# A third PSUM bank for the attention step, a full-width projection buffer, and FFN weights loaded by two queues into four buffers

### What is the reference?

```python
def attn(x):                       # called on layernorm(x)
    q, k, v = split(x @ w_qkv.T)   # to (b, head, d, n)
    q, k = relu(q), relu(k)
    z = 1.0 / (einsum('bhd,bhdn->bhn', k.sum(-1), q) + eps)
    context = einsum('bhdn,bhen->bhde', v, k)
    out = einsum('bhde,bhen->bhdn', context, q) * z[:, :, None, :]
    return out @ w_proj.T + b_proj

def ffn(x):                        # called on layernorm(x)
    return relu(x @ w1 + b1) @ w2 + b2

x = x + attn(layernorm(x))
x = x + ffn(layernorm(x))
```

### Which lines change?

Four things change in the second phase. The attention step takes its PSUM banks from two rings of three, (0, 1, 4) and (2, 3, 5), where it had rings of two; banks 4 and 5 are also those of the layer-norm broadcast, which now waits for the last attention readers. `projtmp` has 8 slots where it had 2. VectorE does all 8 steps of pass2 and then all 8 of x1, where it alternated. w2t has 4 buffers where it had 3, and its odd slabs are issued by GpSimd instead of SyncE, ahead of GpSimd's casts of the same turn.

```diff
-NW2BUF = 3
+NW2BUF = 4
...
-            projtmp = SBB("projtmp", [128, 2, NB_B], F32)
+            projtmp = SBB("projtmp", [128, CK, NB_B], F32)
...
-                        if bb == 0 and d == 0:
-                            WG(nc.sync, s_w2pc, 16 * CK)
-                        WG(nc.sync, s_mmf2, 8 * bb + d - NW2BUF + 1)
-                        kw = 8 * bb + d
-                        s_w2[kw % NW2BUF].inc(nc.sync.dma_start(
-                            w2t[:, kw % NW2BUF, :, :],
+                        eng = nc.sync if d % 2 == 0 else nc.gpsimd
+                        if bb == 0 and d <= 1:
+                            WG(eng, s_w2pc, 16 * CK)
+                        WG(eng, s_mmf2, 8 * bb + d - 3)
+                        s_w2[d % 4].inc(eng.dma_start(
+                            w2t[:, d % 4, :, :],
                             w2bf.ap()[d * 128:(d + 1) * 128, :, :]), 16)
...
+                    ABANK = (0, 1, 4)
+                    ZBANK = (2, 3, 5)
+
                     def emit_attn(p):
+                        pa = ABANK[p % 3]
...
+                        elif p == 2:
+                            WG(nc.tensor, s_lnx2, 8 * (b - 1))
                         else:
-                            WG(nc.tensor, s_aev, 8 * b + p - 1)
-                        s_mmattn.inc(nc.tensor.matmul(PB[p % 2][:, 0:NB], ctxt[:, p, :],
+                            WG(nc.tensor, s_aev, 8 * b + p - 2)
+                        s_mmattn.inc(nc.tensor.matmul(PB[pa][:, 0:NB], ctxt[:, p, :],
                                                       qb[:, b % 2, p, :], start=True, stop=True))
...
                     def emit_zbc(p):
+                        pz = ZBANK[p % 3]
...
+                        elif p == 2:
+                            WG(nc.tensor, s_lnx2, 8 * (b - 1))
                         else:
-                            WG(nc.tensor, s_qz, 8 * b + p - 1)
-                        nc.tensor.matmul(PB[2 + p % 2][:, 0:NB], zsel_sb[:, p, :],
+                            WG(nc.tensor, s_qz, 8 * b + p - 2)
+                        nc.tensor.matmul(PB[pz][:, 0:NB], zsel_sb[:, p, :],
                                          zhi[:, :], start=True, stop=False)
...
                 def emit_bcast2(bb):
                     WG(nc.tensor, s_rhl2, bb + 1)
                     WG(nc.tensor, s_lnx2, 8 * bb)
+                    if bb + 1 < NBB:
+                        WG(nc.tensor, s_aev, 8 * (bb + 1) + 6)
+                        WG(nc.tensor, s_qz, 8 * (bb + 1) + 6)
...
-                        if j <= 1:
-                            WG(nc.scalar, s_x1, 8 * (b - 1) + 7 + j)
-                        else:
-                            WG(nc.scalar, s_x1, 8 * b + j - 1)
-                        s_pev.inc(nc.scalar.activation(projtmp[:, j % 2, :],
+                        WG(nc.scalar, s_x1, 8 * (b - 1) + j + 1)
+                        s_pev.inc(nc.scalar.activation(projtmp[:, j, :],
                                                        PB[6 + j % 2][:, 0:NB], AF.Copy))
...
                     for k in range(CK):
                         emit_pass2(bb, k)
+                    for k in range(CK):
                         emit_x1(b, k)
...
-                        kw = 8 * bb + d
-                        WG(nc.tensor, s_w2[kw % NW2BUF], 16 * (kw // NW2BUF + 1))
+                        WG(nc.tensor, s_w2[d % 4], 16 * (2 * bb + d // 4 + 1))
                         WG(nc.tensor, s_oev, 8 * bb + d - 1)
```

More of the change, by code:

```diff
@@ L537, in emit_zbc @@
                             WG(nc.tensor, s_oev, 8 * (b - 2) + 8)
-                        else:
-                            WG(nc.tensor, s_qz, 8 * b + p - 1)
-                        nc.tensor.matmul(PB[2 + p % 2][:, 0:NB], zsel_sb[:, p, :],
+                        elif p == 2:
+                            WG(nc.tensor, s_lnx2, 8 * (b - 1))
+                        else:
+                            WG(nc.tensor, s_qz, 8 * b + p - 2)
+                        nc.tensor.matmul(PB[pz][:, 0:NB], zsel_sb[:, p, :],
                                          zhi[:, :], start=True, stop=False)
-                        s_mmzbc.inc(nc.tensor.matmul(PB[2 + p % 2][:, 0:NB], zsel_sb[:, p, :],
+                        s_mmzbc.inc(nc.tensor.matmul(PB[pz][:, 0:NB], zsel_sb[:, p, :],
                                                      zlo[:, :], start=False, stop=True))
@@ L551, in build_nc @@
                         WG(nc.scalar, s_mmzbc, 8 * b + p + 1)
-                        s_qz.inc(nc.scalar.activation(zbcs[:, p, :], PB[2 + p % 2][:, 0:NB],
-                                                      AF.Copy))
+                        s_qz.inc(nc.scalar.activation(zbcs[:, p, :],
+                                                      PB[ZBANK[p % 3]][:, 0:NB], AF.Copy))
                         WG(nc.vector, s_mmattn, 8 * b + p + 1)
@@ L558, in build_nc @@
                         s_aev.inc(nc.vector.tensor_tensor(
-                            attnT[:, p, :], PB[p % 2][:, 0:NB], zbcs[:, p, :], ALU.mult))
+                            attnT[:, p, :], PB[ABANK[p % 3]][:, 0:NB], zbcs[:, p, :], ALU.mult))
                     if b >= 1:
@@ L625, in emit_x1 @@
                     s_x1.inc(nc.vector.scalar_tensor_tensor(
-                        x1[:, b2 % 2, k, :], projtmp[:, k % 2, :], bprojc[:, k:k + 1],
+                        x1[:, b2 % 2, k, :], projtmp[:, k, :], bprojc[:, k:k + 1],
                         x1[:, b2 % 2, k, :], ALU.add, ALU.add))
@@ L685, in build_nc @@
                             f2_mm = nc.tensor.matmul(PB[2 + d % 2][:, 0:NB],
-                                                     w2t[:, kw % NW2BUF, w, :],
+                                                     w2t[:, d % 4, w, :],
                                                      hT[:, w, :],
```

### What does the profiler show before the change?

One profiled execution on the slowest core, in us unless ns is written; L12 is line 12 of the kernel. 1 busy time (PEld: TensorE's weight loads), 2 busy tenths in 40 slices (PEclk: granted clock), 3 DMA queues, 4 the chain that ended last, 5 costly groups with the idle time before them and its releaser, 6 DMA issues.

```text
span 2046.7 us, 32175 instructions; the slowest of 8 cores (2032.0 to 2046.7 us)
## 1 busy us (share of the span) xinstructions
PE 1651.0 (81%) x11968; PEld 1134.9 (55%) x12000; DVE 588.6 (29%) x1295; ACT 487.1 (24%) x1033; POOL 84.5 (4%) x154
## 2 busy tenths in 40 slices
PE   0002799999994898998989989899898998989878
PEld 0000343444442485776857768577686776866757
DVE  0001532233312614234142341423414234142220
ACT  0000232333331223131231312313123131231311
POOL 1000000000000100000000000000000000000000
PEclk9999898999997698998989989899898998989989
DMA  9997221211002123515235152351523515235043
GB/s 153 166 122 92 43 41 41 42 42 42 21 21 62 73 104 114 179 61 194 104 114 176 60 197 104 114 181 50 203 104 114 179 53 201 104 114 186 31 176 124
DMA packets 90006, 220.23 MB, mean 108 GB/s; under 512 B 4592, under 2 KB 70128, under 8 KB 72192
## 3 DMA queue, kind: packets, MB, share of 16 engines
q1 hardware_dynamic: 78000, 184.59, 26.0%
q0 software_dynamic: 11856, 33.59, 11.7%
HBM read 226.58 MB, written 33.55 MB: 127 GB/s over the span
## 4 chain that ended last, share of the span: by engine, by line
PE 54%; DVE 6%; issue 5%; ACT 1%; DMA 1%; DVEq 0%; ACTq 0%; SPq 0%
PE PB L660 23%; PE PB L685 21%; PE PB L593 3%; DVE tmp L613 3%; PE PB L540 1%; PE PB L527 1%; PE PB L542 1%; DVE ln L616 1%; PE PB L454 1%; DVE x L625 1%; DMA w2t<-w2bf 1%; PE PB L504 1%; DMA qb<-qsc 1%; ACT zbcs L552 1%; DVE attnT L558 1%
## 5 line engine op out<-in xcount | busy, mean ns | idle before, releaser
L660 PE MATMUL PB<-ln,w_sb 128*128 128x256 bf16 x4096 | 477.9, 281 | 57.2 <-DVE ln L616 56.7
L660 PEld LDWEIGHTS PB<-ln,w_sb 128*128 128x128 bf16 x4096 | 380.1, 100 | 155.2 <-issue 62.4
L685 PE MATMUL PB<-hT,w2t 128*128 128x256 bf16 x4096 | 450.8, 273 | 4.7 <-ACT hT L670 2.2
L685 PEld LDWEIGHTS PB<-hT,w2t 128*128 128x128 bf16 x4096 | 399.0, 98 | 56.5 <-issue 10.5
L670 ACT ACTIVATE hT<-PB,b1c_sb 128x256 bf16<-128x256 f32 x512 | 242.4, 474 | 286.0 <-PE PB L660 285.5
L332 PE MATMUL PAkv<-wqkv_sb,lnx 128*128 128x512 bf16 x1008 | 223.9, 382 | 0.8
L693 DVE SCALAR_TENSOR_TENSOR outb<-PB,b2c_sb,x 128x256 f32<-128x256 f32 x128 | 61.8, 483 | 413.2 <-PE PB L685 413.2
L593 PE MATMUL PB<-attnT,wproj_sb 128*128 128x256 bf16 x1024 | 164.1, 333 | 19.6 <-DVE attnT L558 14.9
L234 PE MATMUL PAst<-xa,ones 128*1 128x512 bf16 x64 | 18.5, 440 | 189.6 <-DMA xa<-xT 189.6
L332 PEld LDWEIGHTS PAkv<-wqkv_sb,lnx 128*128 128x128 bf16 x1024 | 100.2, 98 | 127.1 <-issue 9.3
L593 PEld LDWEIGHTS PB<-attnT,wproj_sb 128*128 128x128 bf16 x1024 | 115.8, 118 | 66.2 <-issue 34.2
(11 more groups left out here) (91 smaller groups left out, 955.1 us busy)
## 6 DMA issues: line engine op xcount, KB each, us to landing
w2t<-w2bf SPq DMA_DIRECT2D x128, 1024.0 KB, 6.2
x<-xT SPq DMA_DIRECT2D x16, 1024.0 KB, 10.3
outT<-outb SPq DMA_DIRECT2D x16, 1024.0 KB, 5.4
w_sb<-w POOLq DMA_DIRECT2D x1, 8192.0 KB, 91.8
w2bf<-w2r POOLq DMA_DIRECT2D x8, 1024.0 KB, 142.9
xa<-xT POOLq DMA_DIRECT2D x8, 1024.0 KB, 9.6
qsc<-qout SPq DMA_DIRECT2D x64, 128.0 KB, 1.9
qb<-qsc SPq DMA_DIRECT2D x16, 512.0 KB, 11.5
```

The lines of the kernel that those rows point to most:

```text
L660: f1_mm = nc.tensor.matmul(PB[w % 2][:, 0:NB], w1_sb[:, c, w * 128:(w + 1) * 128], ln2[:, c, :], start=(c == 0), stop=(c == CK - 1))
L685: f2_mm = nc.tensor.matmul(PB[2 + d % 2][:, 0:NB], w2t[:, kw % NW2BUF, w, :], hT[:, w, :], start=(w == 0), stop=(w == WK - 1))
```

### How long did it take before?

| what | before |
|---|---|
| three runs, us | 2046.08, 2194.32, 2240.27 (median 2194.32) |
| profiled execution, us | 2047.77, span of its slowest core 2046.7 |
| spans of the 8 cores, us | 2032.0 to 2046.7 |
| TensorE busy with matmuls | 1651.0 us, 81% of the span |
| VectorE, ScalarE, GpSimd busy | 588.6, 487.1, 84.5 us |
| FFN1 matmuls (L660), busy and idle before | 477.9 and 57.2 us |
| FFN2 matmuls (L685), busy and idle before | 450.8 and 4.7 us |
| 1 MB loads of w2t, SyncE queue, issue to landing | 6.2 us (median of 128) |
| 1 MB loads of xa, GpSimd queue, issue to landing | 9.6 us (median of 8) |

### What was predicted before the run?

TensorE was taken to bound the second phase, with two stops a turn. 15 turns of 2.1 us (pass2 1.3, attention 0.8) took 32 us off 2047.8, about 2015; 2010 was taken because of the clock, range 1955 to 2055.

### Faster or slower?

The kernel now needs 2.5% less time.

| | before | after |
|---|---|---|
| median of all runs, us | 2048.39 (10 runs) | 1997.0 (10 runs) |
| ratio, 95% interval | | 0.9751 (0.974 to 0.9761) |
| profiled execution, us | 2047.77 | 1996.93 |
| granted clock of its 8 cores | 0.916 to 0.923 | 0.934 to 0.937 |

In some executions the cores of a die show a lower clock and take longer; those are left out of every ratio but not of the medians, and two of the first three runs of before, with their median of 2194.32, were of that kind.

What follows compares the result with a forecast made beforehand.

Steps and rivals of the forecast that it cites:

- a bit of clock: Whole kernel: the sum gave about 2015 us, and the forecast took 2010 because of the clock.
- the two places: TensorE's stops in each second-phase turn: about 3.5 us before FFN1, about 2.9 us inside the attention; the change acts on both.
- Pass2, 1.3 us a turn: Pass2 ahead of FFN1: 9.7 us with x1 in between, about 8.4 us alone as 16 chained operations.
- The wider buffer "earns nothing of its own": Wider projtmp: the projection finishes earlier, but TensorE only waits longer for pass2, so no gain of its own.
- The attention, 0.8 us a turn: Attention: the third bank lets one more step run ahead of ScalarE's first copy of z, gaining one step, 0.8 us.
- The clock staying up, "one chance in five": Attention and first projection outputs: a shorter stop keeps the clock up, 4 us more a turn, about 1955 us; one in five.
- FFN1: the step that failed: Stop before FFN1: with wider projtmp TensorE only waits longer for pass2; no gain was counted for FFN1 itself.
- The 3.5 us that the forecast read for this stop: TensorE's stop before FFN1, waiting for the last step of pass2: about 3.5 us in each turn.
- The way to slower, late slabs of w2: FFN2: odd w2 slabs issued by GpSimd land too late, two a turn costing 75 us, about 2085; slower by over 2%: 0.11.

### Why the time fell by 51 us, and what the prediction had right and wrong

**Main cause.** The second phase goes through a loop, and a turn of it is attention, projection, FFN1, FFN2 and the sums of a layer norm on TensorE; 15 turns do all of these. VectorE now does the eight steps of the second layer norm (pass2) in one piece ahead of the eight additions of the projection (x1), and FFN1, which waits for the last step, can start sooner. With this order and the 8 slots of `projtmp` alone, the kernel took 2009.87 us against 2049.48 (ratio 0.9805): 40 of the 51 us. About half of that is pass2 itself, 21.4 us in 15 turns; 15.5 us is FFN1, which ran at TensorE's full clock in more turns. The second cause is the third PSUM bank of the attention: alone it gave 2034.57 us (0.9929). The w2 buffers and queues gave nothing (1.0017, interval 0.9996 to 1.0038). The product of the three ratios is 0.9752, and the whole change has 0.9751. What lies inside them does not add up in the same way:

| us in 15 turns against before | order and slots alone | banks alone | w2 alone | whole change |
|---|---|---|---|---|
| attention | -1.5 | -14.8 | -0.4 | -16.6 |
| projection outputs and broadcast | -0.3 | -1.8 | -0.1 | -4.4 |
| pass2 | -21.4 | 0.0 | +3.6 | -21.5 |
| FFN1 | -15.5 | +0.8 | -0.2 | -6.3 |
| FFN2 | +0.3 | +0.5 | -1.6 | -1.6 |
| sum of 15 turns | -38.4 | -15.3 | +1.5 | -50.6 |

**The forecast.** It said 2010 us, from a sum of 32 us (15 turns of 2.1 us, that is about 2015) and a bit of clock; measured were 1997.0, inside its range of 1955 to 2055. The direction, the two places and their order of size were right, though it gave a gain within 2% a higher chance (0.47) than the one over 2% that came (0.42). The sum was too small by 19 us of the 51 in 15 turns: FFN1 gave 6.3 us and the projection with the broadcast 4.5, for which it had no term; the attention gave 4.6, pass2 2.0 and FFN2 1.6 more than forecast. Most of this goes with TensorE's clock, which the sum left out; the 5 us that it took off for the clock were a weight on a chance, and that they bring the forecast nearer is luck.

**Pass2, 1.3 us a turn: right.** It was read as a chain of 16 dependent operations of 0.53 us in place of one with x1 in between. Measured: 10.01 to 8.58 us, 1.44 us a turn, the same alone and in the whole change. In the chain after, `tmp` starts at 1273.97, its `ln` at 1274.49, the next `tmp` at 1275.02, 1.05 us for a step; in the chain before, x1 stands between two steps, and one takes 1.26 us (start us, us, what):

```profile
1298.28 0.43 DVE tmp L613
...
1299.14 0.14 DVE x L625
...
1299.54 0.42 DVE tmp L613
```

**The wider buffer "earns nothing of its own": true of time, and misleading.** The slots are what the order stands on. With the order kept and two slots put back the kernel took 2077.99 us, 81 more than after: TensorE waited 99.8 us for copies of the projection, which waited for slots that x1 frees only behind pass2, and in the turn looked at half of the projection ran between pass2 and FFN1 (32 matmuls, 5.4 us). The slots alone were not tried.

**The attention, 0.8 us a turn: the term that was too small.** The reason was right: one step more runs ahead of ScalarE's first copy. Measured was 1.11 us (100.0 to 83.4 us in 15 turns). The starts of the context matmuls in one turn after, from its chain of waits (start us, us, what), show what was missed:

```profile
1265.46 0.27 PE PB L533
...
1266.05 0.21 PE PB L533
...
1266.70 0.33 PE PB L533
...
1267.56 0.32 PE PB L533
```

The steps are 0.59, 0.65 and 0.86 us apart: the clock of this turn fell at 1266.33, after the first and inside the second. Over all turns the clock records show it fall 1.67 us after the first copy of z (the median of 120 turns), where it had been 0.92 us, and stay low for 6.8 us in 84 turns, where before it was 13.7 us in 67 and 10.2 in 33. The prediction took one step of 0.8 us, close to one at the low clock (0.86), and none for the steps that now come before the fall.

**The clock staying up, "one chance in five", 4 us a turn: it came in part.** The clock fell later and stayed low for less time, but it fell: two projection outputs still took 3.40 us a turn (3.49 before). When 20 matmuls on constants filled the rest of that stop (2.3 us a turn), the kernel took 1979.01 us, 17.3 us less in 15 turns than after, and the clock was still low for 3.4 us or more in 103 of 120 turns. So that stop is a cause of the low clock and not the only one, and the price named for it, 60 us, was not reached even then.

The Trainium skill's page "TensorE: Matmul & The Clock Gate" (section "What's actually happening") says that a gate with two states follows how busy the array has been. The traces agree: the clock records of the eight profiled runs hold only 0.5 and 1.0, and with the stop filled the fall, where it came, was 4.7 us after the first copy of z in place of 1.67.

**FFN1: the step that failed.** The prediction held that the wider buffer only makes TensorE wait longer ahead of FFN1, and gave FFN1 itself no term. In the kernel before nearly every turn had a stop of about 3.1 us there, and then some 3.4 us of half clock at FFN1's head: 30.91 us on average. (The 3.5 us that the forecast read for this stop average in one of 8.7 us.) The windows of one turn before, pass2 and then the head of FFN1, show it; the columns are window and length (us), busy us of PE, PEld, DVE, ACT and POOL with their instructions, granted clock, DMA share and GB/s:

```profile
1298.30:1308.20 9.90, 5.79 (x48) 4.09 (x46) 9.07 (x24) 2.30 (x6) 0.00 (x0) 0.99 0.17 70
1308.20:1318.00 9.80, 9.77 (x76) 7.61 (x77) 4.33 (x9) 3.89 (x9) 4.40 (x8) 0.84 0.01 2
```

Where the stop was about 1 to 2 us long, FFN1 took 29.3 us, in 35 turns of after and 80 turns with the order alone; where it was over 2.9 us, 30.9 to 31.0 us, in 85 and 39 turns. Over all eight traces, no FFN1 behind a stop of at most 1.9 us, or behind none, had any low clock (382 turns), and 559 of the 578 behind a longer one had; the other 19, with stops of 2.4 to 3.3 us, show that the length does not settle it alone.

What sets the stop is where the projection ends. In the kernel before each of its later outputs waits for a copy, and the copies wait for x1 (51.1 us from 700 to 2000 us), so the last output ends about 3 us ahead of FFN1 in turns with a shorter and a longer low clock alike (3.2 us at 10.2, 3.1 at 13.7). Its last output and FFN1's first matmuls in the same turn (idle time and releaser in brackets):

```profile
1303.99 1.03 PE L593 MATMUL PB<-attnT,wproj_sb 128*128 128x256 bf16 x8 [0.22 <-ACT projtmp L603]
1308.23 1.01 PE L660 MATMUL PB<-ln,w_sb 128*128 128x256 bf16 x4 [3.20 <-DVE ln L616]
```

With the 8 slots it runs freely, and its clock decides: of the 81 turns with the order alone in which the clock was low for 13.7 us or more, 80 had a short stop, and of the 39 others none. That is where the 15.5 us came from. In the whole change it is the same, 35 of 36 turns and none of 84; but there the banks shorten the low clock to 6.8 us in those 84 (alone they raise such turns from 7 to 48), the projection ends sooner, the stop is 3.4 us again, and only 6.3 us of FFN1's gain is left. What the banks win in the attention is partly paid in FFN1.

That the stop is the cause was shown by taking it away: with 18 matmuls on constants ahead of FFN1, FFN1 took 29.34 us on average and had no low clock in any of 120 turns, 17.3 us less in 15 turns; with the two slots put back, where the late projection leaves no stop, it took 29.36. With the 18 matmuls the time stayed at 1994.37 us, since the low clock of attention and projection lasted 13.7 us in 112 turns (in after 6.8 us in 84) and the earlier stretches took 17.4 us more. The length goes with the moment of the fall: in after all 84 stretches of 6.8 us began 1.48 us or more after the first copy of z and all 36 longer ones 1.45 us or less, while with the 18 matmuls none began later than 1.31 us. Why the clock falls sooner when the later fall is gone was not isolated; it stays open.

**The way to slower, late slabs of w2, did not come.** It had taken 9.6 us for a 1 MB load by GpSimd from loads that also convert, from 2 MB of float32. The slabs that it issues landed in 6.7 us, SyncE's in 7.6, and FFN2 waited for none. The Trainium skill's page "Advanced Engine Details and Errata" (section "DGE: Hardware vs Software") gives GpSimd's descriptors a later first byte, about 1 us against 0.6; at 1 MB nothing of it shows here. A hidden cost was elsewhere: with the w2 part alone, x took 15.9 us to land against 10.3 on the slowest core, and x1 between the steps of pass2 waited for it, 3.3 us in the mean of the cores. With the new order no core shows that wait.

### What carries over to other kernels?

When an engine alternates between work that the next stage waits for and work that nobody needs yet, do the first in one piece; but give the second its buffers, or the order costs more than it brings (here 81 us). Price a stop of TensorE together with the clock that follows it, and look for where the fall moves to: a stop filled in one place gave 17 us there and lost 17 elsewhere, and part of the attention's gain was lost again in FFN1. Change the parts one at a time and compare them in a table of stretches: the totals here added up well inside their intervals (about 0.002 either way; that the product came within 0.0001 is luck), while FFN1's share of them did not.

### What was not expected of the hardware?

- One short stop costs more than itself: in the kernel after and with the order alone, FFN1 is 1.6 us longer (30.9 against 29.3) behind a stop of 2.9 us or more than behind one of 1 to 2 us.
- Slower can be faster further on: in 80 of 120 turns with the order alone, a projection partly at half clock left a stop of only 1.45 us on average ahead of FFN1, and FFN1 ran at the full clock.
- Loads that TensorE no longer waits for delayed another: with a fourth w2 buffer and a second queue, x landed 5.6 us later on the slowest core (15.9 against 10.3; medians of the 8 cores 12.2 to 15.9 against 8.0 to 12.3), with the same bytes moved.
